# Second attention: twelve of the 201 score tiles of each pass exponentiated by VectorE with a polynomial, base-2 scores throughout

### What does this kernel compute?

```python
def _L1_xattn_ref(x, y, wq, bq, wk, bk, wv, bv, wo, bo):      # x (8,512,128)-like, here 1024 rows
    q = (x @ wq + bq).reshape(B, Sq, H, D).transpose(0, 2, 1, 3)     # H = 16, D = 8
    k = (y @ wk + bk).reshape(B, -1, H, D).transpose(0, 2, 1, 3)
    v = (y @ wv + bv).reshape(B, -1, H, D).transpose(0, 2, 1, 3)
    scores = jnp.einsum('bhqd,bhkd->bhqk', q, k) / jnp.sqrt(D)
    attn = jax.nn.softmax(scores, axis=-1)
    out = jnp.einsum('bhqk,bhkd->bhqd', attn, v)
    return out.transpose(0, 2, 1, 3).reshape(B, Sq, E) @ wo + bo
```

### What does the change do?

The queries are scaled by log2(e) as well, so the scores are base-2 exponents; ScalarE's exponential takes ln 2 as its scale. In each pass, three of the 50 blocks (12 tiles) go to VectorE. Every fifth unit from the sixth on holds two of ScalarE's tiles, and its third bank one of VectorE's. A pass still has 67 units. For its tile VectorE runs ten dependent instructions: a maximum that reads PSUM, an addition that rounds, the difference, a multiplication and four multiply-adds of a polynomial of degree five, a shift that makes the power of two, and the last multiply-add. TensorE waits for that first read before it writes the bank again, and for a batch of four finished tiles five units after the fourth one's scores.

```diff
@@ -40,7 +40,9 @@
 NPIECE = G // PIECE
 MASKED = -1.0e30
 LOWEST = -3.0e38
-EXP_RANGE = 60.0
+LOG2E = float(np.log2(np.e))
+LN2 = float(np.log(2.0))
+EXP_RANGE = 60.0 * LOG2E
 LN_EPS = 1e-5
...
-        SC1 = float(DH1) ** -0.5
+        SC1 = float(DH1) ** -0.5 * LOG2E
...
-        NSLOT, NBANK = 12, 3
-        ex1 = sb(b8, "ex1", [P, NSLOT, TB])
+        NBANK, NHELD = 3, 4
+        BATCH, BATCHES, EVERY, FIRST_U = 4, 3, 5, 6
+        NOWN = BATCH * BATCHES
+        OWN = [FIRST_U + EVERY * i for i in range(NOWN)]
+        REGULAR = FULL1 - BATCHES
         NPASS = NQ * NB
-        NTILE = 4 * FULL1 + 1
-        NU = NTILE // NBANK
-        assert NTILE % NBANK == 0 and NSLOT % NBANK == 0
-
-
...
+        NTILE = 4 * REGULAR + 1
+        NSUM = REGULAR + 1
+        ex1 = sb(b8, "ex1", [P, NHELD * NBANK, TB])
+        power = sb(b8, "power", [P, 2 * BATCH, TB])
+        score, whole_, part = (sb(b8, name, [P, TB]) for name in ("score", "whole_part", "part"))
+        poly = score
+        UNITS, at = [], 0
+        while at < NTILE:
+            n = NBANK - 1 if len(UNITS) in OWN else NBANK
+            UNITS.append(list(range(at, at + n)))
+            at += n
+        NU = len(UNITS)
+        assert at == NTILE and max(OWN) + EVERY < NU
+        PLACE = {tile: (u, n) for u, tiles in enumerate(UNITS) for n, tile in enumerate(tiles)}
+        LATE_AT = {OWN[BATCH * (b + 1) - 1] + EVERY: b for b in range(BATCHES)}
+        LAST_OF = [min(4 * g + 3, NTILE - 1) for g in range(NSUM)]
+        READY_AT = [PLACE[tile][0] + 2 for tile in LAST_OF]
+        LOW2, ROUND2 = -118.0, ROUND + 127.0
+        POWER = (1.0000000716546564, -0.6931469670638629, 0.2402211972393386, -0.055507132749627305,
+                 0.009675541330686871, -0.0013276471518916786)
+        def block_of(g):
+            return g if g < REGULAR else FULL1
+        def own_before(k):
+            w, u = divmod(k, NU)
+            return w * NOWN + sum(1 for o in OWN if o < u)
+        def bank(w, u, n):
+            return (w * NU + u) % 2 * NBANK + n
+        def slot(w, u, n):
+            return (w * NU + u) % NHELD * NBANK + n
...
+                        if own_before(w * NU + u - 1):
+                            pe.wait_ge(S("own_read"), own_before(w * NU + u - 1))
+                    for n, tile in enumerate(UNITS[u]):
+                        g, j = block_of(tile // 4), tile % 4
+                        if g < FULL1:
+                            last = score_tile(w, ps[:, bank(w, u, n), :], 0, g, j)
+                        else:
+                            for hh in range(4):
+                                last = score_tile(w, ps[LEFT * hh:LEFT * (hh + 1), bank(w, u, n), :], LEFT * hh, g, hh)
+                    if u in OWN:
+                        b, j = divmod(OWN.index(u), BATCH)
+                        last = score_tile(w, ps[:, bank(w, u, NBANK - 1), :], 0, REGULAR + b, j)
                     last.then_inc(S("scored1"), 1)
 
...
+                def own_values(w, b):
+                    quad = w // NB
+                    pe.wait_ge(S("powered"), w * NOWN + BATCH * (b + 1))
+                    for j in range(BATCH):
+                        last = M.matmul(ps[32 * j:32 * j + VW, 6 + w % 2, :], V1[:, quad % 2, REGULAR + b, VW * j:VW * j + VW],
+                                        power[:, (w * NOWN + BATCH * b + j) % (2 * BATCH), :], start=False, stop=False,
+                                        tile_position=(0, 32 * j))
+                    last.then_inc(S("power_used"), 1)
                 for w in range(NPASS):
                     for u in range(NU):
                         scores(w, u)
-                        for g in range(NG):
-                            if w and ready_at(g) == NU + u:
+                        for g in range(NSUM):
+                            if w and READY_AT[g] == NU + u:
                                 values(w - 1, g)
-                        for g in range(NG):
-                            if ready_at(g) == u:
+                        for g in range(NSUM):
+                            if READY_AT[g] == u:
                                 values(w, g)
-                for g in range(NG):
-                    if ready_at(g) >= NU:
-                        pe.wait_ge(S("exped1"), (NPASS - 1) * NU + ready_at(g) - 1)
+                        if u in LATE_AT:
+                            own_values(w, LATE_AT[u])
+                for g in range(NSUM):
+                    if READY_AT[g] >= NU:
+                        pe.wait_ge(S("exped1"), (NPASS - 1) * NU + READY_AT[g] - 1)
                         values(NPASS - 1, g)
...
-                        over = w * NTILE + NBANK * u + NBANK - 1 - NSLOT
-                        if over >= 0:
-                            act.wait_ge(S("summed1"), group_of(over) + 1)
-                        s, b = slot(w, NBANK * u), bank(w, NBANK * u)
-                        C.activation(ex1[:, s:s + NBANK, :], ps[:, b:b + NBANK, :], ACT.Exp)\
+                        if w * NU + u >= NHELD:
+                            ow, ou = divmod(w * NU + u - NHELD, NU)
+                            act.wait_ge(S("summed1"), ow * NSUM + UNITS[ou][-1] // 4 + 1)
+                        s, b, n = slot(w, u, 0), bank(w, u, 0), len(UNITS[u])
+                        C.activation(ex1[:, s:s + n, :], ps[:, b:b + n, :], ACT.Exp, scale=LN2)\
                             .then_inc(S("exped1"), 1)
             @block.vector
             def _(dve):
-                dve.wait_ge(S("o1_zero"), 1)
-                for w in range(NPASS):
+                def read_sums(w):
                     quad, tb = divmod(w, NB)
-                    dve.wait_ge(S("summed1"), (w + 1) * NG)
+                    dve.wait_ge(S("power_used"), (w + 1) * BATCHES)
+                    dve.wait_ge(S("summed1"), (w + 1) * NSUM)
                     for j in range(4):
                         V.tensor_copy(o1[32 * j:32 * j + VW, quad, tb * TB:(tb + 1) * TB],
                                       ps[32 * j:32 * j + VW, 6 + w % 2, :]).then_inc(S("o1_read"), 1)
+                def power_of_two(w, i):
+                    m = w * NOWN + i
+                    if m:
+                        dve.wait_ge(S("powered"), m)
+                    dve.wait_ge(S("scored1"), w * NU + OWN[i] + 1)
+                    V.tensor_scalar(score[:, :], ps[:, bank(w, OWN[i], NBANK - 1), :], LOW2, None, ALU.max)\
+                        .then_inc(S("own_read"), 1)
+                    dve.wait_ge(S("own_read"), m + 1)
+                    dchain(V.tensor_scalar(whole_[:, :], score[:, :], ROUND2, None, ALU.add))
+                    dchain(V.scalar_tensor_tensor(part[:, :], whole_[:, :], ROUND2, score[:, :], ALU.subtract, ALU.subtract))
+                    dchain(V.tensor_scalar(poly[:, :], part[:, :], POWER[5], None, ALU.mult))
+                    for k in (4, 3, 2, 1):
+                        dchain(V.scalar_tensor_tensor(poly[:, :], poly[:, :], POWER[k], part[:, :], ALU.add, ALU.mult))
+                    bits = whole_[:, :].bitcast(I32)
+                    dchain(V.tensor_scalar(bits, bits, 23, None, ALU.logical_shift_left))
+                    if m // BATCH >= 2:
+                        dve.wait_ge(S("power_used"), m // BATCH - 1)
+                    V.scalar_tensor_tensor(power[:, m % (2 * BATCH), :], poly[:, :], POWER[0], whole_[:, :], ALU.add, ALU.mult)\
+                        .then_inc(S("powered"), 1)
+                dve.wait_ge(S("o1_zero"), 1)
+                for w in range(NPASS):
+                    if w:
+                        read_sums(w - 1)
+                    for i in range(NOWN):
+                        power_of_two(w, i)
+                read_sums(NPASS - 1)
     q1s.close()
     k1s.close()
```

More of the change, by code:

```diff
@@ L1833, in program @@
     with ExitStack() as b8:
-        NSLOT, NBANK = 12, 3
-        ex1 = sb(b8, "ex1", [P, NSLOT, TB])
-        NPASS = NQ * NB
-        NTILE = 4 * FULL1 + 1
-        NU = NTILE // NBANK
-        assert NTILE % NBANK == 0 and NSLOT % NBANK == 0
[L1842 to L1857, removed]
+        NBANK, NHELD = 3, 4
[3 more added lines that the diff above has]
+        REGULAR = FULL1 - BATCHES
+        NPASS = NQ * NB
+        NTILE = 4 * REGULAR + 1
[27 more added lines that the diff above has]
+            return (w * NU + u) % NHELD * NBANK + n
         with nc.Block() as block:
@@ L1868, in _ @@
                     sp.wait_ge(S("scored1"), (quad - 1) * NB * NU)
-                    sp.wait_ge(S("summed1"), (quad - 1) * NB * NG)
+                    sp.wait_ge(S("summed1"), (quad - 1) * NB * NSUM)
                     load_quad(sp, quad, S(f"k1_in{quad % 2}"), S(f"v1_in{quad % 2}"))
@@ L1873, in _, with score_tile @@
             def _(pe):
+                def score_tile(w, out, col, g, hh):
+                    quad, tb = divmod(w, NB)
+                    rows_ = slice(64 * (hh % 2), 64 * (hh % 2) + ROWS1)
```

(11 more changed lines are left out.)

### What did one profiled run look like?

One profiled execution on the slowest core, in us unless ns is written; L12 is line 12 of the kernel. 1 busy time (PEld: TensorE's weight loads), 2 busy tenths in 40 slices (PEclk: granted clock), 3 DMA queues, 4 the chain that ended last, 5 costly groups with the idle time before them and its releaser, 6 DMA issues. The chain is left out here.

```text
span 1851.5 us, 22757 instructions
## 1 busy us (share of the span) xinstructions
PE 1582.9 (85%) x8261; PEld 603.4 (33%) x8261; DVE 854.8 (46%) x2331; ACT 1373.1 (74%) x1441; POOL 169.9 (9%) x154
## 2 busy tenths in 40 slices
PE   6789788898998993776789999999999999985996
PEld 4463354554554552533211111111111111113442
DVE  7768999999999997473400000000000000003223
ACT  5737687888887874313289999999999999982332
POOL 4840211111111101000000000000000000000000
PEclk8869899999999996787689999999999999997998
DMA  3430968979769679350000004000500000003000
GB/s 103 144 117 0 184 150 177 202 155 210 174 151 230 152 179 241 78 152 7 18 1 1 1 1 63 13 1 1 75 1 1 1 1 1 1 1 98 0 1 12
DMA packets 69263, 143.41 MB, mean 77 GB/s; under 512 B 21993, under 2 KB 40642, under 8 KB 68218
## 3 DMA queue, kind: packets, MB, share of 16 engines
q0 software_dynamic: 13616, 75.73, 20.5%
q1 hardware_dynamic: 55098, 65.30, 13.2%
q10 hardware_dynamic: 432, 0.85, 0.1%
HBM read 52.65 MB, written 13.99 MB: 36 GB/s over the span
## 5 line engine op out<-in xcount | busy, mean ns | idle before, releaser
L1936 ACT ACTIVATE ex<-ps 128x1536 f32<-128x1536 f32 x536 | 721.9, 1494 | 6.0 <-PE ps L1890 6.0
L1905 PE MATMUL ps<-ex,V 128*9 128x512 f32 x3200 | 419.8, 597 | 0.5 <-ACT ex L1936 0.4
L850 PE MATMUL ps<-K,qst 128*128 128x512 f32 (+1 forms) x832 | 392.9, 604 | 30.7 <-ACT srow L920 20.7
L1890 PE MATMUL ps<-Q,K 52*128 52x512 bf16 (+1 forms) x1632 | 322.8, 385 | 39.1 <-ACT ex L1936 34.2
L1946 DVE COPY o<-ps 9x512 f32<-9x512 f32 x32 | 22.0, 687 | 714.2 <-PE ps L1909 713.5
L1051 DVE MAX8 cand<-srow 128x8 f32<-128x200 f32 (+1 forms) x1024 | 318.7, 359 | 8.7 <-ACT srow L920 8.6
L1011 DVE SCALAR_TENSOR_TENSOR both<-srow,top,both 128x1536 f32<-128x1536 f32 (+1 forms) x128 | 239.4, 1870 | 21.2 <-ACT both L937 21.0
L920 ACT COPY srow<-ps 128x1024 f32<-128x1024 f32 (+1 forms) x224 | 205.1, 924 | 46.1 <-PE ps L850 45.7
L937 ACT ACTIVATE both<-srow,shift 128x1536 f32<-128x1536 f32 (+1 forms) x128 | 209.4, 1638 | 23.2 <-DMA both<-both 21.8
L1890 PEld LDWEIGHTS ps<-Q,K 52*128 52x128 bf16 (+1 forms) x1632 | 60.7, 94 | 448.1 <-ACT ex L1936 433.1
L850 PEld LDWEIGHTS ps<-K,qst 128*128 128x128 f32 x832 | 150.8, 198 | 166.5 <-issue 116.1
(11 more groups left out here) (333 smaller groups left out, 1087.2 us busy)
## 6 DMA issues: line engine op xcount, KB each, us to landing
both<-both POOLq DMA_DIRECT2D x69, 768.0 KB, 8.9
v_ring<-v_rows SPq DMA_DIRECT2D x84, 256.0 KB, 6.3
both<-both POOLq DMA_DIRECT2D x23, 898.0 KB, 13.1
K<-k_parts SPq DMA_DIRECT2D x48, 204.0 KB
k_parts<-kl SPq DMA_DIRECT2D x12, 384.0 KB, 2.6
V<-v_rows SPq DMA_DIRECT2D x4, 900.0 KB, 6.7
v_rows<-v1g SPq DMA_DIRECT2D x12, 288.0 KB, 3.8
srow<-v_rows SPq DMA_DIRECT2D x1, 3200.0 KB, 17.5
```

What stands on the lines that cost most here:

```text
L850: last = M.matmul(ps[:, BANK_OF[item] + b, 0:c1 - c0], qst[:, h, :], K0[:, c0:c1], start=True, stop=True)
L1890: last = M.matmul(out, K1[rows_, quad % 2, hh // 2, keys], Q1[rows_, 4 * quad + hh, tb * TB:(tb + 1) * TB], start=True, stop=True, tile_po ...
L1905: last = M.matmul(out, V1[:, quad % 2, g, VW * j:VW * j + VW], ex1[:, slot(w, 4 * g + j), :], start=g == 0, stop=False, tile_position=(0, ...
L1936: C.activation(ex1[:, s:s + NBANK, :], ps[:, b:b + NBANK, :], ACT.Exp)\
```

### What were the times without the change?

| profile before | |
|---|---|
| time of the profiled execution | 1853.31 us |
| its span in the profile | 1851.5 us |
| TensorE busy | 1582.9 us (85%) |
| ScalarE busy | 1373.1 us (74%) |
| VectorE busy | 854.8 us (46%) |
| second attention, first exponential to start of the last value matmul | 933.5 to 1662.9 us |
| from 1150 to 1300 us: ScalarE, TensorE, VectorE busy | 149.43, 143.18, 2.75 us of 150 |
| granted TensorE clock from 1150 to 1300 us | 1.00 of full |

### What was expected?

The prediction took ScalarE to bound the second attention, then all three engines level with VectorE slowest: 3.6 us less a pass, 29 us in 8 passes, a third given back, 18 us left, so 1838 us, range 1818 to 1866 us.

### What happened to the run time?

Change in run time: -0.48%.

The changed kernel takes 1845.9 us (median of 8 runs, 1843.4 to 1851.1) where the kernel before took 1855.8 us in the same session: a ratio of 0.9952, with a 95% interval of 0.9936 to 0.9968. It is faster by half a per cent; the medians differ by 9.9 us. The profiled execution's span went from 1851.5 to 1842.4 us, and the second attention, from the start of its first exponential to that of its last, from 726.4 to 717.9 us: 8.5 of the 9.1 us lie there, where the change acts.

The account below looks back on a forecast made before the run.

Parts of the forecast that it names:

- ScalarE bounds the second attention: Second attention before the change: 536 exponentials keep ScalarE busy for 721.9 us, idle only 6.0 us; TensorE close behind.
- A shortened exponential saves about 0.45 us, 5.4 us a pass: ScalarE, 12 of a pass's 67 exponentials: each loses a third, leaving ScalarE 85 us of the 90.2 us a pass.
- TensorE costs about 85 us a pass and now stands level: TensorE, second attention: 0.42 us a tile, 201 tiles a pass, matmuls as many as before, so level with ScalarE's 85 us.
- A tile takes VectorE 6.4 us: VectorE's ten instructions: seven at 0.69 us, three at 0.42 us, gaps of 0.03 us; 4.8 + 1.3 + 0.3 us.
- the feared 7.2 us: Slower case: VectorE's shift and one-source passes run at 0.69 us, TensorE waits, about 1882 us; slower by over 0.2%: 0.24.
- All three engines need 6.3 to 6.4 us for five units; VectorE is the slowest by a little and sets 86.6 us a pass: Second attention: eleven VectorE intervals of 6.4 us and twelve full units make a pass of 86.6 us, 3.6 us less.
- Waits for the batches and uneven units give back a third, 11 of 29 us: TensorE, in order without slack, waits for VectorE's batch three times a pass; with uneven units, 18 us of gain remain.
- those 29 us: Gain in the second attention before any give-back: 3.6 us less a pass, 29 us in 8 passes.
- The range: Whole kernel's time: 1818 to 1866 us.
- the sign: Whole kernel: faster by over 0.2% with chance 0.67, within 0.2% 0.09, slower by over 0.2% 0.24.
- The likeliest time: Whole kernel's predicted time: 1838 us.

### Why was the prediction right in direction and too large in size?

The main cause of the measured outcome: the change takes 41 us of work from ScalarE (12 exponentials in each of 8 passes, from 1.33 to 0.90 us from start to start), but only 10 us came through, because ScalarE and TensorE work in turns. They take turns unit by unit (three score tiles; a pass has 67 units) over two sets of PSUM banks, and a unit in which TensorE also multiplies a block of four tiles with the values costs it 1.51 us, more than ScalarE's 1.33 us. It was not TensorE's mean load: its 85.5 us of work in a pass (67 x 0.53 us of scores and 51 x 0.98 us of values) would by that sum have let a pass fall to 85.5 us, but it fell from 90.8 to 89.7 us only, with both engines waiting. With the value matmuls on three quarters of their columns in the changed kernel, the time fell from 1845.9 to 1826.3 us; with VectorE's polynomial two multiply-adds shorter as well, to 1810.3 us, 40.7 us under the kernel before with the same relief of TensorE (1851.0 us). That it is the number of bank sets which keeps TensorE from running ahead is read from its waits for the exponentials and from the code; no run had a third set.

- *ScalarE bounds the second attention.* Right: with TensorE's value matmuls on three quarters of their columns, the kernel before gained only 5 us (1855.6 to 1851.0 us).
- *A shortened exponential saves about 0.45 us, 5.4 us a pass.* Right: 0.43 us from start to start, 5.2 us a pass. By the Trainium skill (ScalarE: Activation LUTs, Step-by-step: what each stage is for) ScalarE passes one element a partition in 0.833 ns whatever the function; 512 elements fewer took 0.43 us less here, so the trace agrees.
- *TensorE costs about 85 us a pass and now stands level.* Right: 0.53 us for the scores of a unit and 0.98 us for a block's values stayed as they were, and from 1150 to 1300 us TensorE was busy 145.2 us and ScalarE 145.5 us.
- *A tile takes VectorE 6.4 us.* Right: seven instructions of 0.69 us, three of 0.43 us and the gaps made 6.46 us; the shift ran at the faster rate, so the feared 7.2 us did not come. The Trainium skill (VectorE: DVE Perf Modes, The perf-mode tier table) gives `tensor_scalar` on fp32 out of SBUF twice the rate of `tensor_tensor`, and, under Why PSUM operands drop a tier, the single rate to fp32 with an operand in PSUM; the trace agrees: `tensor_scalar` took 427 ns out of SBUF and 692 ns out of PSUM. The two-source `scalar_tensor_tensor`, which that table does not list, took 692 ns.
- *All three engines need 6.3 to 6.4 us for five units; VectorE is the slowest by a little and sets 86.6 us a pass.* Wrong as the kernel stands: the pass took 89.7 us. Five units took 6.50 to 6.53 us even away from the batches, and no less when the tile was two multiply-adds shorter; that kernel took 1846.4 us against 1845.9 us. VectorE sat idle for its scores before 40 of its 96 tiles. VectorE's length counted only after TensorE had been relieved: then five units took 6.48 us from batch to batch, VectorE's own pace, and the shorter polynomial brought 16 us more (1826.3 to 1810.3 us).
- *Waits for the batches and uneven units give back a third, 11 of 29 us.* This is the term that was mis-sized (a third of 29 us would be under 10 us; the sum takes 11). By the measured times 19 of those 29 us went. Relieving TensorE alone in the changed kernel gave 19.6 us back. The waits for batches (four finished tiles of VectorE's, which TensorE takes together, three times a pass) were little of it: TensorE's matmuls stood still for VectorE for 0.8 us in the whole kernel, and the run with the shorter polynomial, which had no such wait, came out the same. The rest is turn-taking, the more so where a batch stands. A unit with values costs TensorE 1.51 us against ScalarE's 1.33 us, so ScalarE waits (13.8 us in the profiled execution); a unit without values costs it 0.53 us, and then TensorE often waits for ScalarE to free the banks (20.5 us), and the time is lost on both sides.

The give-back has a part that the sum left out: what the rearrangement costs by itself. With the short exponentials made full length again and all else as changed, the kernel took 1866.6 us, 11 us more than before; in the profiles 9 us of it lie in the second attention. There a batch's value matmuls stand in a unit that used to have none, and the distances between the exponentials show the loss at the batches: 0.35 us at each of the two inside a pass and 0.8 us at its end, where the third stands beside the last blocks, while the other units were 0.2 us shorter. How much of the 0.8 us is the batch and how much the order at the end was not tried. TensorE's matmuls never waited for VectorE in that run. So the account is: 9 to 11 us lost by the rearrangement, 17 to 21 us won by the shorter exponentials, 10 us net, and 20 to 24 us more of the shorter exponentials' 41 us kept back by the other engines.

The range held the time, and the sign was right. The likeliest time was 8 us too low.

### What carries over to other kernels?

Before the change ScalarE was busy for 99.6% of the stretch looked at, and TensorE's 85.5 us of work filled 94% of a pass of 90.8 us. Work taken from ScalarE could then be worth at most the other 6%, 42 us in 8 passes, and 10 us came: where two engines alternate over two sets of buffers, what one waits in a light unit can't be saved for a heavy one. So look at the partner's longest unit, not at its mean (here 1.51 us against a mean of 1.28 us). And when work moves to a third engine, ask in which slot its results come back: results collected in batches fill the slots in which the partner used to catch up (here 0.35 us a batch inside a pass).

### What did the runs show of the hardware?

An integer shift on 128x512 elements in place took VectorE 427 ns, as long as an fp32 addition or multiplication with a constant (427 and 427 ns): it is not in the slow class of the two-source instructions (692 ns). Dependent VectorE instructions, each waiting on the one before, started 0.03 us after its end, so a chain of ten lost 0.3 us in all to its waits.

Value matmuls cut from 512 to 384 columns took 0.77 to 0.81 us in place of 0.98 us for a block, about four fifths of the time for three quarters of the columns.

ScalarE's exponentials have longer durations in the run with TensorE relieved alone (a mean of 1.53 us of the full ones, 1.46 us in the changed kernel), while their starts are as close or closer (1.33 us): durations that overlap can't be added, and the start-to-start distance is the price. Nor is the busy time the work: the same 536 exponentials kept ScalarE busy for 698.8 us in the changed kernel and for 680.1 us with TensorE and VectorE relieved, so the fall from 721.9 to 698.8 us shows only 23 of the 41 us taken away.
